# Moving the second pass's adjacency traffic, value products and Y loads in an attention and aggregation kernel

## The edit

In the second pass a load of the adjacency no longer brings all 2048 columns of one block, but one column group (two pieces of 512 columns in each row) of both blocks, and each store writes one group too. Group 1 of a period is loaded, and group 0 stored, once the first block's low half is transposed (`pl_in`); group 0 of the next period is loaded, and group 1 stored, once the transposes of a row tile of x1 are done (`x1t_in`). In the first pass the two value products of a period, the splits of their operands, the evictions of their results and the store of these stand later in the order of their engines. Behind the passes the loads of Y wait for later transposes, two of them for those of the first adjacency tile.

```diff
 def second_period(q):                       # GpSimd
     i = q - NP
-    if i >= 2:
-        pool.wait_ge(x1t_in, 32 * (2 * i - 3))
+    pool.wait_ge(pl_in, 16 * (2 * q - 1))
     if i >= 1:
-        for b in range(2):
-            load_adj(q, b)
-    if i >= 3:
-        store_y(2 * i - 5)
-    if i == 1:
-        pool.wait_ge(pl_in, 16 * (2 * NP + 1))
-    for b in range(2):
-        store_adj_again(q, b)
+        load_adj_columns(q, 1)
+    store_adj_columns(q, 0)
     if i >= 2:
         store_x1(2 * i - 4)
     if i >= 3:
+        store_y(2 * i - 5)
+    if i >= 2:
+        pool.wait_ge(x1t_in, 32 * (2 * i - 2))
+    else:
+        pool.wait_ge(pl_in, 16 * 2 * q)
+    if q + 1 < 2 * NP:
+        load_adj_columns(q + 1, 0)
+    store_adj_columns(q, 1)
+    if i >= 3:
         store_sums(i - 3)
...
+def columns(a, gr):
+    return a.rearrange("p (h g c) -> p h g c", h=2, g=2)[:, :, gr, :]
+def load_adj_columns(q, gr):
+    pool.wait_ge(s_adj, OUT * (group(q - 1, gr) + 1))
+    for b in range(2):
+        n = 2 * (q - NP) + b
+        if q == NP:
+            pool.wait_ge(ab_st[b], 16 * NP)
+        elif b == 0:
+            pool.wait_ge(t_st[gr], T_DONE + 32 * (q - NP))
+        pool.dma_start(columns(adjh[:, b, :], gr), columns(adj[n * P:(n + 1) * P, HALF:2 * HALF], gr))\
+            .then_inc(adj_in[gr], 16)
...
+def store_adj_columns(q, gr):
+    pool.wait_ge(adj_in[gr], 16 * NP + 32 * (q - NP + 1))
+    for b in range(2):
+        n = 2 * (q - NP) + b
+        pool.dma_start(columns(adj_bf[n * P:(n + 1) * P, HALF:2 * HALF], gr), columns(adjh[:, b, :], gr))\
+            .then_inc(t_st[gr], 16)
...
+load_y(3)                                   # behind the passes; before: ahead of the wait for pl_in
+store_sums(NP - 3)
+pool.wait_ge(pl_in, 32 * NT)
+pool.wait_ge(x1t_in, 32 * (NT - 2))
 load_y(4)
-store_sums(NP - 3)
-pool.wait_ge(x1t_in, 32 * (NT - 2))
+pool.wait_ge(at_in[0][0], 16 * PARTS)
 load_y(5)
 load_y(6)
...
 def period(q):                              # TensorE
     if q >= 1:
         weigh(g0, 0)
-    if second is not None:
-        values_product(second)
     scores(q, 1, P1)
     scores(q, 1, P7)
     weigh(g0, 1)
+    if second is not None:
+        values_product(second)
     scores(q, 1, P6)
     scores(q, 1, P2)
-    if second is not None:
-        values_product(second + 1)
     weigh(g0, 2)
     scores(q, 1, P5)
     scores(q, 1, P4)
     weigh(g0, 3)
+    if second is not None:
+        values_product(second + 1)
...
 # ScalarE, first pass: second_values_high behind prob_high(q - 1, 1), values_out_high(second) behind
 # magnitude(q, 0, C12), values_out_high(second + 1) at the period's end; second pass: exponentials and
 # prob_high of the first block one place earlier, around seed(q, 0, EP)
 # VectorE, first pass: values_out_low of the second product in the next period
 # SyncE, first pass: store_second_values in the next period, behind turn_low(2 * q - 2)
```

More of the change, by code:

```diff
@@ L518, in first_period @@
                     turn_low(2 * q - 2)
+                    if FIRST_STEP < q <= FIRST_STEP + STEPS:
+                        store_second_values(q - 1 - FIRST_STEP)
                     if q == 1:
@@ L548, in first_period @@
                         load_x_first(2 * (q + 2) + 1)
-                    if FIRST_STEP <= q < FIRST_STEP + STEPS:
-                        store_second_values(q - FIRST_STEP)
                     if q == FIRST_STEP - 1:
@@ L656, in _ @@
                 turn_high(last)
-                turn_low(last)
                 turn_x1_high(NT - 3)
                 turn_x1_low(NT - 3)
+                turn_low(last)
                 load_x_again(NT - 1)
@@ L663, in _ @@
                     sp.wait_ge(ab_st[b], 16 * NP)
-                    sp.wait_ge(t_st[b], T_DONE + 16 * (NP // 2 + 1))
+                    sp.wait_ge(t_st[b], T_DONE + 32 * (NP // 2 + 1))
                 for part in range(PARTS):
@@ L690, in _ @@
                 for b in range(2):
-                    sp.wait_ge(t_st[b], T_DONE + 16 * NP)
+                    sp.wait_ge(t_st[b], T_DONE + 32 * NP)
                     sp.wait_ge(key_in[b], 16 * (NP + 1))
@@ L783, in load_adj @@
                 def load_adj(q, b):
-                    n, half = 2 * (q % NP) + b, q // NP
+                    n = 2 * q + b
                     if q >= 1:
                         pool.wait_ge(s_adj, OUT * group(q - 1, 1) + (C12 if b else C21) + 1)
-                    if 1 <= q <= NP:
                         pool.wait_ge(ab_st[b], 16 * q)
-                    elif q > NP:
-                        pool.wait_ge(t_st[b], T_DONE + 16 * (q - NP))
-                    pool.dma_start(adjh[:, b, :], adj[n * P:(n + 1) * P, half * HALF:(half + 1) * HALF]).then_inc(adj_in[b], 16)
+                    pool.dma_start(adjh[:, b, :], adj[n * P:(n + 1) * P, 0:HALF]).then_inc(adj_in[b], 16)
+                def columns(a, gr):
[10 more added lines that the diff above has]
+                            .then_inc(adj_in[gr], 16)
                 def load_right(gr, k):
@@ L817, in _ @@
                     load_right(1, k)
-                load_adj(NP, 0)
+                load_adj_columns(NP, 0)
                 load_right(1, P3)
[L820 to L826, removed]
+                load_adj_columns(NP, 1)
+                def store_adj_columns(q, gr):
[4 more added lines that the diff above has]
+                            .then_inc(t_st[gr], 16)
                 def store_x1(n):
@@ L873, in second_period @@
                     if i >= 3:
+                        store_y(2 * i - 5)
[7 more added lines that the diff above has]
+                    if i >= 3:
                         store_sums(i - 3)
                     if i == NP - 1:
-                        pool.wait_ge(x1t_in, 32 * (NT - TC))
                         for c in range(3):
@@ L879, in second_period @@
                     if i >= 2:
+                        store_x1(2 * i - 3)
                         store_y(2 * i - 4)
-                        store_x1(2 * i - 3)
                 for q in range(NP, 2 * NP):
                     second_period(q)
-                pool.wait_ge(x1t_in, 32 * (NT - TC + 1))
-                load_y(3)
                 store_y(NT - 5)
@@ L1501, in first_period @@
                     seed(q, 0, BU2)
-                    if FIRST_STEP <= q < FIRST_STEP + STEPS:
-                        second_values_high(q - FIRST_STEP)
                     if q == 1:
@@ L1507, in first_period @@
                     prob_high(q - 1, 1)
+                    if FIRST_STEP <= q < FIRST_STEP + STEPS:
+                        second_values_high(q - FIRST_STEP)
                     magnitude(q, 0, C11)
                     magnitude(q, 0, C22)
-                    if FIRST_STEP <= q < FIRST_STEP + STEPS:
-                        values_out_high(second)
                     seed(q, 1, AB)
@@ L1517, in first_period @@
                     magnitude(q, 0, C12)
+                    if FIRST_STEP <= q < FIRST_STEP + STEPS:
+                        values_out_high(second)
                     seed(q, 1, BCU)
                     seed(q, 1, BU2)
-                    if FIRST_STEP <= q < FIRST_STEP + STEPS:
-                        values_out_high(second + 1)
                     if q + 1 < NP:
@@ L1531, in first_period @@
                     copy_first(2 * q - 2)
+                    if FIRST_STEP <= q < FIRST_STEP + STEPS:
+                        values_out_high(second + 1)
                 first_start()
@@ L1578, in second_period @@
                         x1_high(2 * i - 4)
+                    exponentials(q - 1, 0)
                     seed(q, 0, EP)
+                    prob_high(q - 1, 0)
                     if i >= 3:
                         y_copy(2 * i - 5)
-                    exponentials(q - 1, 0)
-                    prob_high(q - 1, 0)
                     seed(q, 0, BCU)
@@ L1961, in masked @@
                     n, half = 2 * (q % NP) + b, q // NP
-                    dve.wait_ge(adj_in[b], 16 * (q + 1))
+                    if half == 0:
+                        dve.wait_ge(adj_in[b], 16 * (q + 1))
+                    else:
+                        dve.wait_ge(adj_in[gr], 16 * NP + 32 * (q - NP + 1))
                     wait(dve, p_lo, 2 * q + b - 1)
@@ L2081, in first_period @@
                     maximum(q - 1, 1)
+                    if FIRST_STEP < q <= FIRST_STEP + STEPS:
+                        values_out_low(MT + 2 * (q - 1 - FIRST_STEP) + 1)
                     if q == 1:
@@ L2134, in first_period @@
                         t_low(q + 1, False)
-                    if FIRST_STEP <= q < FIRST_STEP + STEPS:
-                        values_out_low(MT + 2 * (q - FIRST_STEP) + 1)
                     added(q, 1, C22)
@@ L2348, in _ @@
                 x1_row(NT - 3)
+                x1_low(NT - 3)
                 prob_low(2 * NP - 1, 1)
-                x1_low(NT - 3)
                 sums_low(NP - 3)
```

## The computation

```python
q, k, v = x @ Wq.T + bq, key @ Wk.T + bk, value @ Wv.T + bv     # x, key, value: 4096 x 512
s = (q @ k.T) / 4096 ** 0.5 * adj                               # adj: 4096 x 4096, zeros and ones
s = where(abs(s) < 1e-5, -1e9, s)
x1 = layernorm(x + (softmax(s) @ v) @ Wm.T + bm)
out = layernorm(x1 + relu((adj @ x1) @ W1.T + b1))
```

## Where the time went without the edit

| what | before |
|---|---|
| median of 3 runs | 2226.38 us (2222.9 to 2229.72) |
| the profiled execution | 2214.24 us, span 2212.4 us |
| busy, share of the span | PE 90%, DVE 69%, ACT 38%, POOL 7% |
| first pass's second part, 425 to 845 us | PE busy 377.24 us, granted clock 0.97, DMA share 0.73 |
| second pass, 880 to 1760 us | PE busy 736.39 us, DVE 569.26, ACT 356.10, granted clock 0.92, DMA share 0.67 |
| aggregation, 1850 to 2212 us | PE busy 351.73 us, granted clock 0.99 |

### Profiler output for the unedited kernel

One profiled execution on the slowest core, in us unless ns is written; L12 is line 12 of the kernel. 1 busy time (PEld: TensorE's weight loads), 2 busy tenths in 40 slices (PEclk: granted clock), 3 DMA queues, 4 the chain that ended last, 5 costly groups with the idle time before them and its releaser, 6 DMA issues.

```text
span 2212.4 us, 26164 instructions
## 1 busy us (share of the span) xinstructions
PE 1983.9 (90%) x8859; PEld 886.4 (40%) x8859; DVE 1536.6 (69%) x3200; ACT 847.9 (38%) x1134; POOL 162.3 (7%) x262
## 2 busy tenths in 40 slices
PE   8999999998999999978788888888888789999998
PEld 5444444443444343433333333333333334444443
DVE  7878887766677665666666666666666734888887
ACT  6665555444445544434343433344443410000000
POOL 5000000000000001000000000000000100000000
PEclk9999999999999999989999999999999899999999
DMA  8447999876677769866666666666667799455452
GB/s 312 177 151 170 249 229 238 213 189 177 176 195 196 197 174 276 219 136 143 138 150 140 148 150 142 149 152 139 150 133 150 197 200 287 119 136 144 119 127 73
DMA packets 547301, 384.80 MB, mean 174 GB/s; under 512 B 444912, under 2 KB 471536, under 8 KB 545392
## 3 DMA queue, kind: packets, MB, share of 16 engines
q1 hardware_dynamic: 515808, 261.16, 49.1%
q0 software_dynamic: 31376, 122.17, 20.7%
HBM read 190.32 MB, written 117.44 MB: 139 GB/s over the span
## 4 chain that ended last, share of the span: by engine, by line
PE 51%; DVE 19%; DMA 10%; ACT 8%; SPq 6%; issue 5%; DVEq 0%; ACTq 0%
PE ps L1206 15%; PE ps L1054 13%; PE ps L1075 11%; DMA PT<-Phl 10%; SPq L455 5%; DVE Phl L2000 4%; PE ps L1005 4%; DVE prob L1972 3%; PE ps L987 3%; ACT Phl L1434 3%; ACT prob L1426 3%; DVE small L1978 2%; PE ps L1170 2%; PE ps L1087 2%; DVE prob L1984 2%
## 5 line engine op out<-in xcount | busy, mean ns | idle before, releaser
L1054 PE MATMUL ps<-KG,left 128*128 128x512 f16 x2688 | 651.7, 392 | 144.0 <-ACT ps L1414 138.6
L1075 PE MATMUL ps<-V,PT 128*128 128x512 f16 x3072 | 718.2, 385 | 17.9 <-issue 17.9
L1075 PEld LDWEIGHTS ps<-V,PT 128*128 128x128 f16 x3072 | 304.5, 99 | 398.6 <-issue 49.9
L1054 PEld LDWEIGHTS ps<-KG,left 128*128 128x128 f16 x2688 | 266.2, 100 | 488.6 <-issue 194.4
L2000 DVE SCALAR_TENSOR_TENSOR Phl<-prob,Phl 128x2048 f16<-128x2048 f32 x64 | 146.7, 2292 | 305.4 <-DMA PT<-Phl 217.8
L1421 ACT ACTIVATE small<-prob 128x512 f32<-128x512 f32 x256 | 159.5, 628 | 387.4 <-DVE prob L1972 383.6
L1978 DVE TENSOR_SCALAR small<-small,eps_s,neg_s 128x512 f32<-128x512 f32 x256 | 136.5, 541 | 109.1 <-ACT small L1421 109.1
L1434 ACT ACTIVATE Phl<-prob 128x2048 f16<-128x2048 f32 x64 | 121.8, 1903 | 163.0 <-DMA PT<-Phl 160.9
L1984 DVE CUSTOM_DVE_ANT_0 prob<-prob,small 128x512 f32<-128x512 f32 x256 | 174.4, 688 | 4.0
L1414 ACT ACTIVATE ps<-ps 128x512 f32<-128x512 f32 x192 | 111.5, 581 | 161.1 <-PE ps L1054 161.1
L1654 ACT ACTIVATE p<-ps 128x512 f32<-128x512 f32 x14 | 8.4, 597 | 349.6 <-PE ps L1206 349.6
(11 more groups left out here) (225 smaller groups left out, 2018.0 us busy)
## 6 DMA issues: line engine op xcount, KB each, us to landing
adjh<-in_adj POOLq DMA_DIRECT2D x64, 512.0 KB, 7.1
adj_bf<-adjh SPq DMA_DIRECT2D x32, 512.0 KB, 6.7
adj_bf<-adjh POOLq DMA_DIRECT2D x32, 512.0 KB, 8.9
left_dram<-left SPq DMA_DIRECT2D x16, 896.0 KB, 5.9
xraw<-in_x_t SPq DMA_DIRECT2D x8, 1024.0 KB, 9.1
t_dram<-tq POOLq DMA_DIRECT2D x8, 1024.0 KB, 5.4
t<-t_dram SPq DMA_DIRECT2D x32, 256.0 KB, 7.2
x_in<-in_x SPq DMA_DIRECT2D x32, 256.0 KB, 3.2
```

Of the source, the lines that this page charges most:

```text
L1054: last = nc.tensor.matmul(ps[:, bank, :], left[:, s, k, d * P:(d + 1) * P], KG[gr][:, RIGHT[k], m, d, :], start=(first and n == 0), stop=( ...
L1075: last = nc.tensor.matmul(ps[:, BU + b, :], PT[:, b, s, m, :], V[:, v, m, :], start=(m == 0 and n == 0), stop=(m == MT - 1 and n == 2))
```

## Timing with the edit

The edit saved 10.1% of the run time.

| | before | after |
|---|---|---|
| median | 2228.05 us (2222.9 to 2235.82, 4 runs) | 2004.85 us (2000.38 to 2008.32, 4 runs) |
| span of the profiled execution | 2212.4 us | 2003.7 us |
| PE, DVE, busy share | 90%, 69% | 96%, 77% |

The ratio is 0.8994, with a 95% interval of 0.8962 to 0.9027. The kernel became 223 us faster; the forecast was 81 us, to 2145 us.

The account below looks back on a forecast made before the run. TensorE was taken to bound the second pass only between stalls. 78 us from the second pass's transposes and 12 us from the first pass made 90 us, kept as 81: 2145 us, range 2100 to 2200.

Parts of the forecast that it names:

- which wait and which part: Second pass: adjacency loads and stores slow the first block's transposes; ScalarE and VectorE wait, idling TensorE 114.2 us.
- the price of a pair with nothing beside it: Second pass: the first block's two transposes should take 12.6 us, saving 5.2 us in each of 15 periods, 78 us.
- the clock: Second pass: removing TensorE's idle stretches should also recover some of the low clock; no size given.
- the first pass's waits: First pass: later value products should meet finished operands, saving some 12 of TensorE's 16.6 us of waiting.
- VectorE's chain as the next limit: VectorE's own chain of a period may become the limit, so the 90 us sum was kept as 81.
- The other side: Second pass: late column group lands too late for VectorE, 7 us in 15 periods, 105 us, near 2241 us; slower 0.07.
- Y's later loads: Behind the passes: the later loads of Y were put at nothing either way.

## Review

### Why the prediction was right in its mechanism and wrong in its size

**The main cause.** In the second pass the loads and stores of the adjacency were in flight beside the transposes of a period's first block. In the period at 1299 us they took 17.9 us where they take 6.8 us by themselves (over all periods, the median went from 17.7 to 7.1 us), and ScalarE, VectorE and then TensorE waited for them. With the adjacency's loads and stores moved behind the transposes in the kernel before (and the stores of Y and x1 in the same code of GpSimd with them), the kernel went from 2221.19 to 2061.76 us in one run. With the whole change but this traffic at its old places it took 2143.41 us in one run, against 2004.85. The rest of the gain is the first pass: with its moves alone the kernel took 2159.01 us against 2221.19.

**Right: which wait and which part.** The prediction named the transposes of the first block as what starts the stalls, and the adjacency's traffic as what slows them. In the kernel before, ScalarE's next high half and VectorE's next low half both waited for these transposes, and TensorE then waited 6.54 us for the copy that ScalarE made behind that high half:

```profile
1313.53 1.91 ACT L1434 ACTIVATE Phl<-prob 128x2048 f16<-128x2048 f32 x1 [10.36 <-DMA PT<-Phl]
...
1317.30 2.29 DVE L2000 SCALAR_TENSOR_TENSOR Phl<-prob,Phl 128x2048 f16<-128x2048 f32 x1 [12.72 <-DMA PT<-Phl]
```

VectorE's waits on these transposes fell from 205.7 to 28.8 us, and putting back the adjacency's stores, its loads, or both with the stores of Y, gave 2043.84, 2079.07 and 2143.41 us instead of 2004.85. The Trainium skill, DMA: Bandwidth & Descriptors, "Issuing engines are not separate DMA queues", says that transfers started by the scalar, sync or gpsimd engine run on the same 16 DMA engines and interleave. The trace agrees: SyncE's transposes of a first block slowed from 6.8 to 18.7 us beside GpSimd's transfers.

**Wrong: the price of a pair with nothing beside it.** This is the step that failed. The prediction took 12.6 us for a pair, from the last block, "with no adjacency traffic near it", so 5.2 us saved in each of 15 periods, 78 us; the second pass gave 162 us. No adjacency was in flight beside that block, but other traffic was. These are the DMA queues of the kernel before, first in the last block's stretch (1755 to 1768 us), then in the slow period (1299 to 1318 us); after them comes the kernel after in the same part of a period (1180 to 1188 us). The columns are packets, MB and the share of the 16 engines.

```profile
q1 hardware_dynamic: 4444, 1.42, 51.2%
q0 software_dynamic: 432, 1.57, 44.5%
```

```profile
q0 software_dynamic: 736, 2.62, 62.8%
q1 hardware_dynamic: 5198, 1.31, 43.6%
```

```profile
q1 hardware_dynamic: 4160, 1.05, 69.4%
```

In the last block GpSimd's queue (q0) held 44.5% of the engines' time, nearly as much as SyncE's (q1), which carries the transposes. A 1 MB load of Y had been issued at 1755.96 us, 0.8 us behind the transpose:

```profile
1755.12 1.93 SPq L455 DMA_TRANSPOSE PT<-Phl  x1
...
1755.96 0.76 POOL L843 DMA_DIRECT2D Y<-y_dram  x1 [16.16 <-DMA x1T<-x1hl]
```

Stores of Y and x1 followed at 1758.27 and 1758.80 us. The reference was itself a slowed pair; in the changed kernel too, where no adjacency is beside it either, the last block's pair took 10.7 us, with stores of Y and x1 issued 3 us behind it. With q0 empty the pair takes 6.8 us, so a period like the one at 1299 us saved 11.1 us, not 5.2. The 16 pairs ahead of the last sum to 284 us before and 117 us after, 167 us less, close to the 162 us that the second pass gave.

**Left without a number: the clock.** The prediction said that some low clock "should also" come back and put no term for it into the sum. The row of one stall shows what it was: six matmuls took as long as twelve do elsewhere (2.75 us).

```profile
1316.07 2.72 PE L1054 MATMUL ps<-KG,left 128*128 128x512 f16 x6 [6.54 <-ACT ps L1414]
```

That is 0.45 us each against 0.23, the lower of the two levels (1.2 against 2.4 GHz; the granted clock in 1316 to 1318.5 us is 0.50), just after 6.5 us of idleness. Over the second pass the granted clock was 0.92 before and 1.00 after, and TensorE's busy time fell from 744.73 to 702.94 us for the same matmuls. So by TensorE's account 42 of the 162 us are clock and 120 us are idle time. These are not to be added to the 167 us of the pairs, which are the same gain seen from the transposes. But they say what the clock was needed for: with TensorE's 744.73 us of work unchanged, the pass of 891 us could have lost at most 146 us.

**Wrong: the first pass's waits were read from a window that began too late, and from one row of two.** The prediction took 12 of 16.6 us, from a window that began at 560 us. The value products start behind 428 us. In the whole stage, 428 to 861 us, the rows of the kernel before are these:

```profile
PE ps L1005 <- DVE vvhl L2019: 27.4, 8, 4.3
PE ps L1005 <- DVE vvhl L1807: 13.0, 8, 1.6
```

The first is the wait for the split operand, the second the wait for VectorE to take the first product out of the bank that both products use. The sum is 40.4 us, all of it gone in the kernel after. In the same stage TensorE's busy time fell by 11 us, from 390.22 to 378.93 us for the same matmuls, as the granted clock rose from 0.97 to 0.99. A wait of 5.1 us ahead of a product with V is new. TensorE's idle time fell by 38 us in all, and with the 11 us that is the 49 us by which this stage shortened.

**Wrong: VectorE's chain as the next limit.** The prediction cut its sum from 90 to 81 us for this. After the change a second-pass period takes 45.5 us (728.6 / 16), of which TensorE is busy 43.9 (702.94 / 16), and over the whole kernel TensorE has 78% of the chain that ended last, against 51% before, and VectorE 9%, against 19%. VectorE did not become the limit.

**The other side did not come.** The prediction feared that the late column group would land after VectorE wants it, for 105 us in all. In the period read from the kernel after, it was issued 17.7 us ahead of its use, and VectorE's waits for the adjacency in the second pass sum to 0.7 us.

**Y's later loads** were put at nothing. The stretch from the last maximum to the end took 460 us before and 462 us after, so nothing was won there; they were not tried alone. ScalarE's new order was not priced; with it put back the kernel took 2001.61 us against 2004.85, which is no difference.

### What to carry to other kernels

When a stage waits for small, urgent transfers, look at what other queues have in flight in the same few microseconds, and move bulk traffic behind the urgent transfers; here it was also split by what is used first, to make room for that; whether whole blocks would have done at the new places was not tried. Take the price of a transfer with nothing beside it from a stretch in which the queues' view shows nothing beside it, not from a stretch that merely lacks the suspect. Read a wait over the whole stage in which its work runs, with all its rows, and give the low clock behind each stall a number: busy time at the low clock sets how far a stage can shrink. It is a part of the same gain and not a term on top of the waits.

### What the runs showed of the hardware

Transposes by DMA that SyncE issued slowed beside plain transfers that GpSimd issued. The median pair took 7.1 us with none of the adjacency beside it, 10.7 us beside its stores and 12.6 us beside its loads; that cost the kernel 39 us for the stores alone and 74 us for the loads alone. With both, and with the stores of Y back as well, it cost 139 us. Whether the 26 us beyond the sum come from the loads and stores together or from Y's stores was not tried.

In one period with only the loads put back, and one with only the stores put back, the loads and the stores each moved 1.05 MB, but the loads did it in 1088 packets that held 57.3% of the 16 engines over a stretch of 13 us, and the stores in 320 packets that held 30.4% over 11 us. Loads cost more than stores here, and this may be why; it was not tried.

In the moved loads and stores the contiguous pieces of a row are 512 columns instead of 2048, and the DMAs are twice as many (64 loads of 256 KB for 32 of 512 KB). At the old places, with the first pass's moves in both, the small pieces took 2143.41 us in one run, against 2159.01 us for whole blocks. ScalarE's order and Y's places behind the passes differ between these two as well, so this only says that no cost of the smaller pieces is seen.
